# Preparing cross attention's first group inside self attention, and adding products that nobody reads to some quads

**Profiler page.** How to read it: one execution, slowest core, us unless ns; L and a number is a source line. 1 busy time by engine, 2 the same in 40 slices (tenths; PEclk the granted TensorE clock), 3 DMA queues, 4 the chain that set the end, 5 groups by cost and what they waited for, 6 DMA issues and landing times. The chain is left out here.

```text
span 1280.5 us, 18708 instructions
## 1 busy us (share of the span) xinstructions
PE 1053.7 (82%) x5899; PEld 673.2 (53%) x5920; DVE 701.4 (55%) x2071; ACT 619.1 (48%) x2044; POOL 340.3 (27%) x281
## 2 busy tenths in 40 slices
PE   3677868877388887999998989998998888887885
PEld 1335444543145444788886354545445556665563
DVE  2557475765387676746542265546456525532564
ACT  1336344454387676443433264435344355534775
POOL 3033323234244346511010142312224230003210
PEclk9887898889699898999999999999999989988998
DMA  5303030300622102000002000000000000001001
GB/s 194 99 1 99 1 100 2 95 6 9 192 59 59 48 4 100 1 0 0 0 1 74 9 1 9 2 1 10 1 1 1 2 21 1 0 2 52 1 17 50
DMA packets 32745, 42.28 MB, mean 33 GB/s; under 512 B 2577, under 2 KB 27793, under 8 KB 32529
## 3 DMA queue, kind: packets, MB, share of 16 engines
q1 hardware_dynamic: 31808, 40.38, 9.9%
q10 hardware_dynamic: 848, 0.83, 0.2%
HBM read 20.23 MB, written 2.10 MB: 17 GB/s over the span
## 5 line engine op out<-in xcount | busy, mean ns | idle before, releaser
L468 POOL TENSOR_TENSOR p<-p,recip 128x512 f32<-128x512 f32 x192 | 207.3, 1080 | 507.2 <-DVE recip L497 507.1
L458 ACT ACTIVATE p<-masked,nmax 128x128 f32<-128x128 f32 x512 | 198.8, 389 | 230.7 <-DVE nmax L484 229.7
L509 DVE COPY pt<-pair 128x512 f32<-128x512 f32 x192 | 130.8, 682 | 121.0 <-PE pair L441 120.3
L358 PE MATMUL pair<-hid_part,w_part 128*128 128x512 f32 x456 | 120.8, 406 | 11.4 <-DVE hid_part L1786 10.4
L441 PE MATMUL pair<-ident,p 128*128 128x128 f32 x768 | 122.9, 287 | 1.9 <-POOL p L468 1.9
L358 PE MATMUL pair<-xe,w_part 128*128 128x512 f32 x480 | 117.7, 396 | 3.0 <-DVE hid L1279 2.2
L441 PEld LDWEIGHTS pair<-ident,p 128*128 128x128 f32 x768 | 92.7, 146 | 50.6 <-issue 36.5
L458 ACT ACTIVATE p<-pair,nmax 128x128 f32<-128x128 f32 x256 | 90.7, 374 | 54.2 <-DVE nmax L490 54.0
L358 PEld LDWEIGHTS pair<-hid_part,w_part 128*128 128x128 f32 x456 | 89.5, 197 | 32.3 <-issue 13.4
L358 PEld LDWEIGHTS pair<-xe,w_part 128*128 128x128 f32 x480 | 90.6, 189 | 24.3 <-DVE hid L1279 3.1
L458 ACT ACTIVATION_READ_ACCUMULATOR p<-masked,nmax 128x1 f32 x512 | 95.6, 187 | 0.0
(11 more groups left out here) (211 smaller groups left out, 1815.9 us busy)
## 6 DMA issues: line engine op xcount, KB each, us to landing
weights_b<-parts SPq DMA_DIRECT2D x36, 128.0 KB
stack<-parts SPq DMA_DIRECT2D x36, 128.0 KB
q_stack<-parts SPq DMA_DIRECT2D x24, 128.0 KB
k_stack<-parts SPq DMA_DIRECT2D x24, 128.0 KB
weights_a<-parts SPq DMA_DIRECT2D x24, 128.0 KB
context<-in_ctx SPq DMA_DIRECT2D x8, 256.0 KB, 3.3
weights_a<-in_w SPq DMA_DIRECT2D x2, 1024.0 KB, 7.5
out_x<-x_t SPq DMA_DIRECT2D x4, 512.0 KB, 3.1
```

Of the source, the lines that this page charges most:

```text
L358: mm = eng.matmul(to, w, x, start=start and n == 0, stop=stop and n == len(passes) - 1)
L458: e = eng.activation(self.p[:, n % (TURN + 1), h, :], src, ACT.Exp, bias=self.nmax[:, n % 2, h:h + 1], scale=scale, accum_out=self.sums[:, ...
L468: eng.tensor_tensor(self.p[:, m % (TURN + 1)], self.p[:, m % (TURN + 1)], self.recip[:, m % (TURN + 1)].unsqueeze(2).to_broadcast([P, QUAD ...
L509: eng.tensor_copy(self.pt[:, m % self.depth].rearrange("p h k -> p (h k)"), t_pair[:, m % 2, :]).then_inc(s["pt_ready"].sem, 1)
```

**Starting point.**

| what | value |
|---|---|
| time, median of 3 runs | 1277.77 us (1276.22 to 1281.73) |
| profiled execution | 1282.25 us, span 1280.5 us |
| PE busy | 1053.7 us, 82% |
| DVE busy | 701.4 us, 55% |
| ACT busy | 619.1 us, 48% |
| POOL busy | 340.3 us, 27% |
| mean granted TensorE clock | 0.934 |

**Computes.**

```python
x = rms_norm(hidden, ln_in_w)                      # float32
q, k, v = split(where(vm, x @ v_qkv, x @ l_qkv))   # 16 heads of 16, rotary on q and k
ctx = softmax(causal(q k^T / 4)) v
hidden = hidden + where(vm, ctx @ v_dense, ctx @ l_dense)
ci = rms_norm(hidden, ln_post_cross_w)
cq = ci @ cq_w                                     # 16 heads of 8
ck, cv = split(encoder_outputs @ ckv_w)
hidden = hidden + (softmax(cq ck^T / sqrt(8)) cv) @ cdense_w
...                                                # expert MLP, media attention, feed forward, two memory fusions
```

**Modification.** The projection, split, stacking and values of cross attention's group 0 move into steps 6 to 12 of self attention's last group, with buffers that live through both stages and signals of their own. Self attention gets two unread bf16 products of 128x128 by 512 columns ahead of the transposes in steps 0, 1, 3, 4, 10 and 15 of groups 0 to 2 and in every step of the last group. The loads of the next stage's weights (`load_weights(eng, 2)`) are now the first thing cross attention's DMA queue does, ahead of the encoder outputs ("context") of group 1.

```diff
-        def __init__(self, own, score, mask, value, unit, place, first, post, head, together=1, warm=0):
+        def __init__(self, own, score, mask, value, unit, place, first, post, head, together=1, warm=lambda n: 0):
...
-                    for _ in range(self.warm):
+                    for _ in range(self.warm(n)):
                         eng.matmul(t_pair[:, m % 2, :], expert[:, 0, 0:P], expert[:, 0, 0:GT], start=True, stop=True,
...
-            self.res = sb("res", [P, 2, GT], F32, own)
-            for k in ("hi_ready", "mid_ready", "lo_ready", "res_ready"):
-                s[k].block(n)
+        def __init__(self, src, parts, res, stacked, signals):
...
+    even_stack = [sb(n, [SLOTS * HD0, HEADS, GT], BF16, both)[:] for n in ("q_stack", "k_stack")]
+    even_val = sb("val", [P, GROUP, HEADS // QUAD, QUAD, TILE], F32, both)
+    projected = sb("projected", [P, 2, GT], F32, both)
+    split_parts = sb("parts", [P, 3, 2, GT], BF16, both)
+    split_res = sb("res", [P, 2, GT], F32, both)
+    cross_context = sb("context", [P, GT], F32, both)
+    class CrossFront:
+        def __init__(self):
+            for n, k in (("cross_proj", 2), ("cross_taken", 2), ("cross_v", 1), ("cross_v_out", QUAD)):
+                s[n].block(k)
+            s["cross_stacked"].block(2 * SLOTS, amount=16)
+            s["cross_ctx"].block(1, amount=16)
+            s["val_clear"].block(2, 1)
+            self.split = Split(projected, [split_parts], split_res, s["cross_stacked"],
+                               ("cross_hi", "cross_res", "cross_mid", "cross_lo"))
+            self.split.src_there = lambda eng, g, i: eng.wait_ge(s["cross_taken"].sem, s["cross_taken"].upto(g, 2))
+        def load(self, eng, g):
+            if g:
+                eng.wait_ge(s["cross_v"].sem, s["cross_v"].upto(g - 1, 1))
+            eng.dma_start(cross_context[:], a["ctx"][:, g * GT:(g + 1) * GT]).then_inc(s["cross_ctx"].sem, 16)
+        def send(self, eng, g, stacks):
+            for part in range(3):
+                self.split.part_there(eng, g, 0, part)
+                for i in range(2):
+                    stack_rows(eng, stacks[i], split_parts[:, :, i, :], i, part, 0, SLOTS, s["cross_stacked"])
+        def project(self, eng, g):
+            cross_norm.there(eng, g)
+            product(eng, bank[6], [(w_cq[:, c, :], norm_xn[:, c, :]) for c in range(FC)])\
+                .then_inc(s["cross_proj"].sem, 1)
+            eng.wait_ge(s["cross_ctx"].sem, s["cross_ctx"].upto(g, 1))
+            eng.wait_ge(cross_norm.dev_ready.sem, cross_norm.dev_ready.upto(g, 1))
+            product(eng, bank[7], [(w_ck, cross_context[:])]).then_inc(s["cross_proj"].sem, 1)
+        def take_projected(self, eng, g):
+            if g:
+                eng.wait_ge(s["cross_res"].sem, s["cross_res"].upto(g - 1, 1))
+            eng.wait_ge(s["cross_proj"].sem, s["cross_proj"].upto(g, 1))
+            eng.activation(projected[:, 0], bank[6], ACT.Copy, scale=HD0C ** -0.5).then_inc(s["cross_taken"].sem, 1)
+            eng.wait_ge(s["cross_proj"].sem, s["cross_proj"].upto(g, 2))
+            eng.activation(projected[:, 1], bank[7], ACT.Copy).then_inc(s["cross_taken"].sem, 1)
+        def values(self, eng, g):
+            eng.wait_ge(s["cross_taken"].sem, s["cross_taken"].upto(g, 2))
+            if g >= 2:
+                eng.wait_ge(s["x_done"].sem, s["x_done"].upto(g - 2, FC))
+            for b in range(GROUP):
+                mm = product(eng, bank[6][:, b * P:(b + 1) * P], [(cross_context[:, b * SEQ:(b + 1) * SEQ], w_cv)])
+            mm.then_inc(s["cross_v"].sem, 1)
+        def take_values(self, eng, g, val):
+            eng.wait_ge(s["cross_v"].sem, s["cross_v"].upto(g, 1))
+            eng.wait_ge(s["val_clear"].sem, s["val_clear"].upto(0, 1 + min(g, 1)))
+            for q in range(QUAD):
+                to = val[:, :, q, :, q * HD0C:(q + 1) * HD0C]
+                src = bank[6].rearrange("p (b i q d) -> p q b i d", b=GROUP, i=QUAD, q=QUAD)[:, q]
+                eng.tensor_copy(to, src).then_inc(s["cross_v_out"].sem, 1)
+    cross_front = CrossFront()
...
-            q_stack = [sb("q_stack", [SLOTS * HD0, HEADS, GT], BF16, own)[:], spare_a]
-            k_stack = [sb("k_stack", [SLOTS * HD0, HEADS, GT], BF16, own)[:], spare_b]
-            val_even = sb("val", [P, GROUP, HEADS // QUAD, QUAD, TILE], F32, own)
+            q_stack = [even_stack[0], spare_a]
+            k_stack = [even_stack[1], spare_b]
+            val_even = even_val
...
             att = Attention(own, score, lambda g, b: causal[:], lambda g, b, q, h: val(g, b)[:, q, h, :], HEADS // QUAD, place,
-                            lambda q: q % 2 == 0, post, spread_head)
+                            lambda q: q % 2 == 0, post, spread_head,
+                            warm=lambda n: 2 if n % QUADS in (0, 1, 3, 4, 10, 15) or n >= QUADS * (GROUPS - 1) else 0)
...
+                    else:
+                        eng.wait_ge(s["cross_taken"].sem, s["cross_taken"].upto(0, 2))
+                        eng.wait_ge(s["cross_v_out"].sem, s["cross_v_out"].upto(0, QUAD))
...
             def pe_beyond(eng, at, slot):
                 if (at, slot) == (2, 0):
                     mean(eng, GROUPS, next_norm, 0)
+                elif (at, slot) == (7, 0):
+                    eng.wait_ge(s["x_done"].sem, s["x_done"].upto(GROUPS - 2, FC))
+                    weights_there(eng, 1)
+                    cross_front.project(eng, 0)
+                elif (at, slot) == (10, 0):
+                    cross_front.values(eng, 0)
...
+                elif (at, slot) == (8, 0):
+                    for ready in (s["hi_ready"], s["res_ready"]):
+                        eng.wait_ge(ready.sem, ready.upto(GROUPS, 0))
+                    cross_front.take_projected(eng, 0)
+                elif (at, slot) == (9, 0):
+                    eng.wait_ge(s["stacked"].sem, s["stacked"].upto(GROUPS, 0))
+                    cross_front.split.high(eng, 0, 0)
+                elif (at, slot) == (11, 0):
+                    cross_front.split.middle(eng, 0, 0)
...
+                elif (at, slot) == (10, 2):
+                    eng.wait_ge(s["lo_ready"].sem, s["lo_ready"].upto(GROUPS, 0))
+                    cross_front.split.rest(eng, 0, 0)
+                elif (at, slot) == (11, 2):
+                    cross_front.take_values(eng, 0, even_val)
+                elif (at, slot) == (12, 2):
+                    cross_front.split.low(eng, 0, 0)
+            def pool_beyond(eng, at, slot):
+                if (at, slot) == (6, 0):
+                    att.wait(eng, "ctx_ready", QUADS * (GROUPS - 1))
+                    eng.memset(even_val[:], 0.0).then_inc(s["val_clear"].sem, 1)
+                    eng.wait_ge(s["val_clear"].sem, s["val_clear"].upto(0, 1))
...
+                    cross_front.load(eng, 0)
...
+                    att.wait(eng, "scores_ready", QUADS * (GROUPS - 1))
+                    cross_front.send(eng, 0, [some[0:SLOTS * HD0C] for some in even_stack])
...
-            split = Split(own, qk, 1)
-            stack = [[sb("stack", [SLOTS * HD0C, HEADS, GT], BF16, own)[:] for _ in range(2)], None]
+            split = cross_front.split
...
-            att = Attention(own, score, None, lambda g, b, q, h: val[:, g % 2, b, q, h, :], HEADS // QUAD, place,
-                            lambda q: q == 0, post, apart_head, warm=2)
+            att = Attention(own, score, None, lambda g, b, q, h: val[g % 2][:, b, q, h, :], HEADS // QUAD, place,
+                            lambda q: q == 0, post, apart_head, warm=lambda n: 2)
...
                 elif (at, slot) == (3, 0):
-                    eng.wait_ge(s["proj_ready"].sem, s["proj_ready"].upto(GROUPS - 1, 1))
+                    eng.wait_ge(s["cross_proj"].sem, s["cross_proj"].upto(GROUPS - 1, 1))
                     next_norm.scaled(eng, 0)
             with nc.Block() as block:
                 @block.sync
                 def _(eng):
-                    for g in range(GROUPS):
-                        if g:
-                            eng.wait_ge(s["v_ready"].sem, s["v_ready"].upto(g - 1, 1))
-                        eng.dma_start(context[:], a["ctx"][:, g * GT:(g + 1) * GT]).then_inc(s["ctx_loaded"].sem, 16)
+                    load_weights(eng, 2)
+                    for g in range(1, GROUPS):
+                        cross_front.load(eng, g)
                         if g >= 2:
                             att.wait(eng, "scores_ready", QUADS * (g - 1))
-                        for part in range(3):
-                            split.part_there(eng, g, 0, part)
-                            for i in range(2):
-                                stack_rows(eng, stack[g % 2][i], split.parts[0][:, :, i, :], i, part, 0, SLOTS)
-                        if g == 0:
-                            load_weights(eng, 2)
+                        cross_front.send(eng, g, stack[g % 2])
                 @block.gpsimd
                 def _(eng):
```

(81 more changed lines are left out.)

24 lines of the change are left out of this document (10 added, 14 removed).

**Estimate beforehand.** The prediction took the serial chain between the attention stages, with PE waiting for the stacks, to be on the path. Its terms, -21.7 + 8 + 3 + 9 - 9 - 1.5, gave about -10 to -12 us: 1266 us, range 1253 to 1275.

**After the run.** The edit saved 0.83% of the run time.

The changed kernel took 1268.36 us (median of 11 runs, 1264.18 to 1276.00), the kernel before 1277.86 us beside it (11 runs, 1276.22 to 1285.97). The ratio is 0.9917 with a 95% interval of 0.989 to 0.9945, so it is faster by 0.5 to 1.1%. The profiled execution has a span of 1265.3 us, where it had 1280.5.

What follows compares the result with a forecast made beforehand.

Steps and rivals of the forecast that it cites:

- The chain off the path: Seam between self and cross attention: project, copy, split, DMA and wait leave the path, minus 21.7 us.
- The moved work costs 8 us in the last group: Self attention's last group: projection, values, residual and copies join nearly full DVE and ACT, plus 8 us.
- The residual on DVE: Self attention's last group: the moved residual subtraction was put at 2.56 us of DVE, within the plus 8 us.
- The context queued behind the weights: Cross attention's group 1: its context, queued behind the next stage's weights, comes late; an estimated stall of 3 us.
- The unread products cost 9 us and give 9 back: Self attention: 0.43 us a pair where PE is the limit, about 9 us; holding the clock returns about 9.
- They also win 1.8 us at the final output: Self attention's output: the first product at full clock takes 3.60 us, not 5.40; 1.8 us there, as much at the final output.
- Cross attention's first quads start warm: Start of cross attention: its first quads begin with the clock already raised, a further gain of 1 to 2 us.

**Why the prediction was right, and where its steps missed.**

The forecast was 1266 us (1253 to 1275), faster; the kernel took 1268.36 us. The main cause is the one that was forecast: cross attention's first group is prepared inside self attention's last, and the serial chain of projection, copy, split and DMA between the two stages is gone. The stretch from self attention's final output product to the first scores of cross attention fell from 31.60 to 8.33 us. With this move alone, and none of the unread products, the kernel took 1263.41 us against 1280.16 of the kernel before on the same chip (ratio 0.9879, interval 0.9845 to 0.9913); with the unread products alone 1277.19 (ratio 0.9984, interval 0.9953 to 1.0015). So the move is the whole gain, about 15 to 17 us. Both kernels with the move and none of the unread products (ratios 0.9879 and 0.9894) did better than the full change (0.9917, and 0.9938 with an interval of 0.9918 to 0.9959 when it was run again), which points to the unread products having taken some of it back.

That the number came within 2.4 us is in part luck. The terms of the forecast add up to -12.2 us, and as the unread products were a wash in it, the move alone was to be worth those 12.2 as well. The move alone measured 16.8 us, and the full change 9.5 (10.1 when run again): two errors of opposite sign.

Point by point:

- *The chain off the path is worth 21.7 us.* It was: the stretch is 23.3 us shorter, of which 1.5 are the final output product at full clock (7.13 us where it took 8.66).
- *The moved work costs 8 us in the last group.* With the move alone that group took 52.46 us, where it was 44.93: 7.5 us. The size was right, the terms less so. The residual on DVE was priced at 2.56 us and took 1.22. Two things made up for it. One is a slower clock: TensorE's busy time in that group grew by 7.35 us, of which the moved products are about 4.2 and the rest the granted clock, which fell from 0.92 to 0.84 (it was 0.50 for some 6 us ahead of the final output); how much of the 7.5 us this is, no run separates. The other is waiting: TensorE idles ahead of the projection for the residual add and ahead of the values for ScalarE's copy (1.15 and 1.13 us with the move alone), and DVE and ScalarE starve behind them (DVE idle 3.3 us for one transposed quad in the changed kernel).
- *The context queued behind the weights stalls cross attention by 3 us.* TensorE waited 3.05 us for it, and the five steps grew by 4.4 us, as the product behind the wait ran at half clock (1.91 us for 1.02). The weight loads had stood ahead of it before the change as well; but then it was issued 6.6 us ahead of the first scores, and now 1.3 us after them, and it took 14.0 us to land. With the context issued first it landed in 3.5 us, the wait was gone and the steps took 13.89 us. In the total no more than 1.1 us of this was seen (1267.24 against 1268.36, intervals that overlap), so its price in the end is open.
- *The unread products cost 9 us and give 9 back, a wash.* This is the step that failed. Within self attention they are one: with them the first three groups take 201.65 us and without them 202.84, the last group 53.93 and 52.46, a net cost of 0.3 us; a second pair of profiles has 255.0 and 254.0 us for the four groups. Without the move they changed nothing that was measured either. On top of the move they seem to be no wash in the total. The full change took 1270.03 us beside a kernel without them that also loads the context first, at 1263.34 us, and that load order alone showed 1.1 us. No two kernels with the move that differ in all of the unread products and in nothing else were run side by side; by their ratios to the kernel before, each timed beside it, the cost is 0.2 to 0.6% in three such pairs, and only for the largest do the intervals not overlap. With the products of the last group left out and those of the first three kept, the kernel took 1263.60 us (4 runs, 1257.57 to 1268.70), no more than without any, so if there is a cost it comes with those of the last group; the scatter is too wide to show it. The profiles have the loss in cross attention, which the unread products do not touch: from its first scores to its last it took 157.00 and 158.93 us in two profiles of the full change, and 151.43 and 149.72 in two without them.
- *They also win 1.8 us at the final output.* The product did run at full clock, 1.5 us faster, but it did so with the move alone as well, and with the unread products alone as well: the gain was written down for the unread products though either half of the change brings it. The two halves do it in different ways. With the unread products the granted clock stayed at 1.00 through the last steps. With the move alone it was 0.50 for some 6 us ahead of the output, after a wait of TensorE for DVE, and was back at 1.00 when the output began: the time at half clock had changed its place, it was not saved.
- *Cross attention's first quads start warm, 1 to 2 us.* They did not. Their granted clock was 0.73 where it was 0.68, and with the stall taken away the five steps took 13.89 us, 0.5 less than before, and 15.37 in the kernel that has no unread products either.

What stays open is why the same instructions of cross attention ran at a lower clock behind the unread products. The projection of its third group waited 1.81 us for the same DVE instruction in both kernels and then took 3.64 us at half clock in the full change and 1.98 at full clock without the unread products. In the full change with the context first, that stretch was quick too (134.28 us from step 5 on, as without them, and 138.17 in the full change), so the unread products are not enough to cause it. It was slow (140.43 us) with the unread products of the first three groups alone, although that kernel's median was 1263.60 us. That it hangs on what TensorE did just before is a guess: no run tests it, and each profile is one execution.

**What to carry to other kernels.**

A stage's first group that is prepared in a block of its own is a serial chain on every engine at once. Put it in the last group of the stage ahead even where that group's engines are full: here 7.5 us of growth bought 23. When two parts of a change both promise the same microsecond (here the clock at the final output), test each alone before both are kept; a raised mean clock (0.944 where it was 0.939 without the unread products, in the profiled executions) is no gain by itself, as that kernel was not the faster one (1268.36 against 1263.41 us). And when a prologue is moved forward, look at what else its time gave to the DMA queue: the weights and the small load behind them used to be issued during the prologue, 6.6 us and more ahead of the first scores; with the prologue gone they are issued when the scores start, and the small load, which a step 10 us later waits for, comes late.

**What the runs showed of the hardware.**

- The same kernel varies by 12 us between its runs, and most of the slow ones were granted a lower clock. In its 11 runs the full change took 1264.18 us at a mean clock of 0.948, 1268.36 at 0.945, and 1275.11 and 1276.00 at 0.939. The order isn't strict (1272.17 at 0.944). The Trainium skill ("TensorE: Matmul & The Clock Gate", section "Part 1: The HAM clock gate") says that the number of matmuls that one and the same kernel runs at the low clock at its start differs from run to run. These runs show a granted clock, taken over the whole kernel, that differs from run to run; how many matmuls ran at the low clock at its start they do not show.
- TensorE's time at half clock can change its place without being saved. The final output product of self attention took 8.66 us with a granted clock of 0.50 in its first part. With cross attention's preparation moved ahead of it and no unread products, the clock was at 0.50 for some 6 us before the output and at 1.00 in it, and the product took 7.13 us; the group ahead of it had the slower clock instead (0.84, was 0.92).
- A load of 256 KB landed 14.0 us after its issue with three loads of 1408 KB ahead of it in the same queue, and 3.5 us after it when it was issued ahead of them.
- One DVE subtraction of 128x1024 took 2.56 us at the seam, where POOL was copying masks at the time, and 1.22 us in the middle of self attention's last group. At the seam it ran from 321.00 to 323.56 us, and POOL's copies from 318.65 to 322.49, so the subtraction ended 1.07 us after them; no run took the copies away.
